# Layer 0 takes 6 of 56 gathered columns a chunk by one-hot matmuls, and layer 1's pick loop holds 9 picks instead of 18

### What does this kernel compute?

```python
# layer 0
m = relu(node_feat[src] + edge_feat)
neigh = segment_sum(m, dst)
out = (1.0 + eps) * node_feat + neigh
# layer 1
cos = sum(norm_h[src] * norm_h[dst], axis=-1)
e = beta * cos
p = exp(e - segment_max(e, dst)[dst])
out = segment_sum(feat[src] * p[:, None], dst) / segment_sum(p, dst)
# x = layernorm(x + layer(x)) after each; layers 2 and 3 follow
```

### What was edited?

In layer 0, from chunk 2 on, GpSimd gathers 50 columns and TensorE picks 6. The picks of chunk c are issued among the interleaved steps of chunk c, VectorE multiplies and reduces each, and makes 4 one-hots and a mask per chunk. The pick keys, which were made after layer 0, are made before it, and the table is split in three bf16 parts in chunk 0. In layer 1 TensorE's loop holds 9 picks and has no back-edge hint, and one-hots are made in halves of 5 and 4 picks, in two tiles (8 instructions for 9 picks instead of 4). The single-column matmul of the histogram goes to bank 3 instead of bank 7.

```diff
+KP0 = 6
+SLOTS0 = ((0, 3, 5, 8, 10, 13), (0, 1, 2, 3, 4, 5))
-KH1 = KP1 // 2
-SPREAD1 = ((0,), (), (1,), (), (2,), (), (3,), (), ())
+HALF1 = (0, 5, SB1)
+SPREAD1 = ((0, 1, (2, 3)), (), (), (), (1, 0, (0, 1)), (1, 0, (2, 3)), (), (), (1, 1, (0, 1)))
...
-        def beside0(c, src_steps, dst_steps):
-            if c < 7:
-                for _ in range(16):
+        def beside0(c, src_steps, dst_steps, ahead=None, behind=None):
+            asked, pick = iter(()), 0
+            for t in range(16 if c < 7 else 6):
+                now = range(pick, pick + 1) if c >= 2 and t in SLOTS0[c >= 7] else range(0)
+                pick += len(now)
+                if ahead:
+                    for k in now:
+                        ahead(c, k)
+                if c < 7:
                     next(src_steps)
-            else:
-                for _ in range(6):
+                else:
                     next(dst_steps, None)
                     next(src_steps, None)
+                if behind:
+                    for k in asked:
+                        behind(c, k)
+                asked = now
+            return asked
...
-            for j in range(C):
+            for j in range(C if c < 2 else C - KP0):
...
         def layer0_t(e, src_steps, dst_steps):
+            def pick(c, k):
+                r = KP0 * (c - 2) + k
+                if r == 0:
+                    e.wait_ge(z0["parts"], 1)
+                if k == 0:
+                    e.wait_ge(z0["oh"], c - 1)
+                if r >= 2:
+                    e.wait_ge(z0["ev"], r - 1)
+                for g in range(PG):
+                    for p in range(3):
+                        n0, n = GROUPS[g]
+                        x_ = e.matmul(ps[6 + r % 2][:, 0:32 * n], OH0[g][:, 128 * k:128 * k + 128],
+                                      QS0[p][:, 32 * n0:32 * (n0 + n)],
+                                      start=g == 0 and p == 0, stop=g == PG - 1 and p == 2)
+                x_.then_inc(z0["pk"], 1)
+
+            rows_t(e, kg, q_kf)
             for c in range(NCH):
-                beside0(c, src_steps, dst_steps)
+                beside0(c, src_steps, dst_steps, ahead=pick)
...
         def layer0_v(e, vc, src_steps, dst_steps):
+            def ready(c):
...
+                for g in range(PG):
+                    x_ = e.tensor_scalar(OH0[g], KB0, ramp[:, g:g + 1], None, ALU.is_equal)
+                x_.then_inc(z0["oh"], 1)
+                e.tensor_tensor(M50[:, :, :], hpb[:, j0:j0 + KP0, None].to_broadcast([128, KP0, PH]),
+                                iot[:, None, 0:PH].to_broadcast([128, KP0, PH]), ALU.is_equal).then_inc(z0["m5"], 1)
+
+            def summed(c, k):
+                r = KP0 * (c - 2) + k
+                if k == 0:
+                    e.wait_ge(z0["m5"], c - 1)
+                    e.wait_ge(z0["relu"], c - 1)
+                e.wait_ge(z0["pk"], r + 1)
+                e.tensor_tensor(PT0[r % 2], ps[6 + r % 2][:, 0:32 * PH].rearrange("p (h f) -> p h f", h=PH),
+                                M50[:, k, :, None].to_broadcast([128, PH, 32]), ALU.mult).then_inc(z0["ev"], 1)
+                e.wait_ge(z0["ev"], r + 1)
+                e.tensor_reduce(G0[c % 2][:, C - KP0 + k, :], PT0[r % 2].rearrange("p h f -> p f h"),
+                                AXX, ALU.add).then_inc(z0["red"], 1)
...
+            pick_keys_v(e, vc)
             for c in range(NCH):
                 s = c % 2
-                beside0(c, src_steps, dst_steps)
+                asked = beside0(c, src_steps, dst_steps, behind=summed)
                 if c:
                     scan(c - 1)
                     e.wait_ge(z0["scan"], c)
+                for k in asked:
+                    summed(c, k)
+                if c == 0:
+                    parts()
+                ready(c + 1)
+                if c >= 2:
+                    e.wait_ge(z0["red"], KP0 * (c - 1))
...
         def layer1_t(e):
-            with nc.Fori(0, 2 * NCH, engines=[e.engine], hint_back_edge=True, head_slot={e.engine: 0}) as i:
-                for k in range(KH1):
-                    if k % SB1 == 0:
-                        e.wait_ge(z1["oh"], i * (NB1 // 2) + k // SB1 + 1)
-                    e.wait_ge(z1["red"], i * KH1 + RED0 + k - 2)
+            with nc.Fori(0, NB1 * NCH, engines=[e.engine], head_slot={e.engine: 0}) as i:
+                for k in range(SB1):
+                    h = int(k >= HALF1[1])
+                    if k == HALF1[h]:
+                        e.wait_ge(z1["oh"], i * 2 + h + 1)
+                    e.wait_ge(z1["red"], i * SB1 + RED0 + k - 2)
...
-                    x_ = e.tensor_scalar(OH1[m % 2][:, g, :], KB1[m % 2][:, :], ramp[:, g:g + 1], None, ALU.is_equal)
+                    x_ = e.tensor_scalar(OH1[h][:, g, :], KB1[m % 2][:, 128 * HALF1[h]:128 * HALF1[h + 1]],
+                                         ramp[:, g:g + 1], None, ALU.is_equal)
```

More of the change, by code:

```diff
@@ L247, in program @@
             q_ktb = [sb(ph, f"qktb{i}", [128, 128], F16) for i in range(2)]
+            q_g, q_kf = (t_[:, :, :].rearrange("p a b -> p (a b)")[:, 0:J] for t_ in O0)
+            rest0 = p4[:, :, :].rearrange("p a b -> p (a b)").bitcast(F32)[:, 5472:6272]
+            idle0 = WR[:, :, :, :].rearrange("p a b c -> p (a b c)")
+            KB0 = rest0[:, 0:64 * KP0].bitcast(F16)
+            OH0 = [idle0[:, 64 * KP0 * g:64 * KP0 * (g + 1)].bitcast(BF16) for g in range(PG - 1)]
+            OH0.append(rest0[:, 64 * KP0:128 * KP0].bitcast(BF16))
+            QS0 = [RX[:, :, :].rearrange("p a b -> p (a b)")[:, 16 * NC * p:16 * NC * (p + 1)].bitcast(BF16) for p in range(2)]
+            QS0.append(sb(ph, "qs0", [128, NC * 32], BF16))
+            M50 = sb(ph, "l0m5", [128, KP0, PH], BF16)
+            PT0 = [t_[:, :, :].rearrange("p a b -> p (a b)")[:, 64 * H:64 * H + 32 * PH].rearrange("p (h f) -> p h f", h=PH)
+                   for t_ in (nd, nd2)]
         l0.close()
         bgs.close()
-        q_g, q_kf = (p4[:, :, :].rearrange("p a b -> p (a b)").bitcast(F32)[:, J * i:J * i + J] for i in range(2))
         with ExitStack() as ph:
@@ L266, in program @@
             KB1 = [sb(ph, f"l1kb{i}", [128, SB1 * 128], F16) for i in range(2)]
-            OH1 = [sb(ph, f"l1oh{i}", [128, PG, SB1 * 128], BF16) for i in range(2)]
+            OH1 = [sb(ph, f"l1oh{i}", [128, PG, 128 * (HALF1[i + 1] - HALF1[i])], BF16) for i in range(2)]
             M51 = [sb(ph, f"l1m5{i}", [128, KP1, PH], BF16) for i in range(2)]
@@ L365, in program @@
         ln = Named(sem, "norm", "var root")
-        z0 = Named(sem, "l0", "g0 g1 e0 e1 added relu mask scan lay o0 o1")
+        z0 = Named(sem, "l0", "g0 g1 e0 e1 added relu mask scan lay o0 o1 kb oh pk ev red m5 parts")
         z1 = Named(sem, "l1", "sq root tab hat tabd hatd g0 g1 k0 starts sl lays fm filled score ev em av spread prod scan lay "
@@ L375, in program @@
                               "nmm masks xc xt xts pq",
-                   z0.over(g0=16 * C * 14, g1=16 * C * 14, e0=16 * 14, e1=16 * 14, added=NCH, relu=NCH, mask=NCH, scan=NCH,
+                   z0.over(g0=16 * (C * 14 - KP0 * 13), g1=16 * (C * 14 - KP0 * 13), e0=16 * 14, e1=16 * 14, added=NCH, relu=NCH, mask=NCH, scan=NCH,
                            lay=NCH, o0=16 * 14, o1=16 * 14)
@@ L380, in program @@
                              o0=16 * 14, o1=16 * 14, cells=NCH, celld=32 * NCH, lastT=2, fa=1, fea=1, fb=1, feb=1,
-                             carry=2, carryT=2, oh=NB1 * NCH, pk=KP1 * NCH, pev=KP1 * NCH, red=RED0 + KP1 * NCH, m5=NCH))
+                             carry=2, carryT=2, oh=2 * NB1 * NCH, pk=KP1 * NCH, pev=KP1 * NCH, red=RED0 + KP1 * NCH, m5=NCH))
         z3.sems["g2"], z3.base["g2"] = z1.over(sent0=16 * 784)[0]
@@ L550, in histogram_v @@
             e.wait_ge(r["base"], 1)
-            a = vc.up(e.tensor_copy(b.rs[:, 0:1], ps[bank2][:, 0:1]).then_inc(vc.sem, 1))
+            a = vc.up(e.tensor_copy(b.rs[:, 0:1], ps[bank2][:, 64:65]).then_inc(vc.sem, 1))
             e.wait_ge(vc.sem, a)
@@ L566, in histogram_t @@
             e.wait_ge(r["cnted"], 2)
-            e.matmul(ps[bank2][:, 0:1], slt[:, :], b.ex[:, NC:NC + 1], start=True, stop=True).then_inc(r["base"], 1)
+            e.matmul(ps[bank2][:, 64:65], slt[:, :], b.ex[:, NC:NC + 1], start=True, stop=True).then_inc(r["base"], 1)
             yield
@@ L923, in rank_src_v @@
         def rank_src_v(e, vc):
-            yield from histogram_v(e, vc, rb, B, lobs, hibs, cs, firsts, 2, 7)
+            yield from histogram_v(e, vc, rb, B, lobs, hibs, cs, firsts, 2, 3)
             yield from places_v(e, vc, rb, B, lobs, hibs, poss, (4, 5, 0, 1))
         def rank_src_t(e):
-            yield from histogram_t(e, rb, B, 2, 7)
+            yield from histogram_t(e, rb, B, 2, 3)
             yield from places_t(e, rb, B, firsts, 2, (4, 5, 0, 1))
@@ L941, in count_dst_v @@
         def count_dst_v(e, vc):
-            yield from histogram_v(e, vc, rd, BD, lobd, hibd, cnt, first, 3, 7)
```

(95 more changed lines are left out.)

### What does the profiler show before the change?

One profiled execution on the slowest core, in us unless ns is written; L12 is line 12 of the kernel. 1 busy time (PEld: TensorE's weight loads), 2 busy tenths in 40 slices (PEclk: granted clock), 3 DMA queues, 4 the chain that ended last, 5 costly groups with the idle time before them and its releaser, 6 DMA issues. The chain is left out here.

```text
span 22608.5 us, 159637 instructions
## 1 busy us (share of the span) xinstructions
PE 11784.0 (52%) x59357; PEld 6802.5 (30%) x59357; DVE 10591.5 (47%) x16496; ACT 2676.6 (12%) x3339; POOL 10664.1 (47%) x10775
## 2 busy tenths in 40 slices
PE   1356626666664410003666566665666566656666
PEld 1256513333331100002333333332333333333333
DVE  2346534555543023333555455554555455545555
ACT  0122210000000000000111111111111111111111
POOL 4656644444445567775444344434443444434443
PEclk9999997888886555556777677777777677767777
DMA  5112120101110122221111111111111111111111
GB/s 147 33 49 58 50 35 25 30 26 26 26 26 21 66 82 67 71 69 33 44 44 43 35 43 41 44 46 33 44 44 46 33 44 43 44 35 43 42 44 45
DMA packets 690149, 1029.62 MB, mean 46 GB/s; under 512 B 265054, under 2 KB 539019, under 8 KB 664699
## 3 DMA queue, kind: packets, MB, share of 16 engines
q1 hardware_dynamic: 324155, 763.42, 9.7%
q0 software_dynamic: 344384, 236.12, 6.4%
q10 hardware_dynamic: 21216, 25.94, 0.3%
HBM read 587.57 MB, written 479.53 MB: 47 GB/s over the span
## 5 line engine op out<-in xcount | busy, mean ns | idle before, releaser
L1892 PE MATMUL ps<-qs,oh 128*128 128x384 bf16 (+1 forms) x33600 | 6488.2, 348 | 3934.7 <-issue 2690.3
L1778 POOL DMA_INDIRECT l3g<-TQ,srcs x5040 | 4763.0, 945 | 6462.6 <-DVE psv L2071 4700.4
L1892 PEld LDWEIGHTS ps<-qs,oh 128*128 128x128 bf16 x33600 | 3343.0, 101 | 7068.3 <-issue 3548.9
L2057 DVE TENSOR_TENSOR pt<-ps,l3m 128x416 f32<-128x416 f32 x2800 | 1633.4, 583 | 5399.4 <-remote 3645.8
L1180 PE MATMUL ps<-qs,l1oh 128*128 128x396 bf16 (+1 forms) x12096 | 2587.3, 380 | 1337.8 <-issue 994.9
L2062 DVE TENSOR_REDUCE l3g<-pt 128x32 f32<-128x416 f32 x2800 | 2421.3, 865 | 95.9
L1083 POOL DMA_INDIRECT T<-p,poss x1568 | 1542.0, 983 | 1913.4 <-DVE p L1263 1412.9
L962 POOL DMA_INDIRECT l0g<-T,srcs x1568 | 1703.1, 1086 | 1317.3 <-ACT p L1016 634.2
L1180 PEld LDWEIGHTS ps<-qs,l1oh 128*128 128x128 bf16 x12096 | 1277.0, 107 | 2647.8 <-issue 1336.6
L1688 POOL DMA_INDIRECT l2g<-Y,t x1568 | 1675.8, 1069 | 808.6 <-issue 475.3
L1292 DVE TENSOR_TENSOR nd<-ps,l1m 128x429 f32<-128x429 f32 x1008 | 606.7, 602 | 1855.0 <-remote 1235.1
(11 more groups left out here) (389 smaller groups left out, 10908.7 us busy)
## 6 DMA issues: line engine op xcount, KB each, us to landing
W<-l3o SPq DMA_DIRECT2D x140, 1792.0 KB, 5.7
kb<-KG SPq DMA_DIRECT2D x280, 320.0 KB
l3g<-TQ,srcs POOLq DMA_INDIRECT x5040
l3t<-AT SPq DMA_DIRECT2D x140, 448.0 KB
bLB<-KT SPq DMA_DIRECT2D x112, 448.0 KB
Y<-yb SPq DMA_DIRECT2D x49, 1024.0 KB
l1kb<-KG SPq DMA_DIRECT2D x112, 288.0 KB
W<-l1o SPq DMA_DIRECT2D x28, 952.0 KB
```

The source lines that it names most:

```text
L1778: e.indirect_dma_start(G3[s][:, j, :], None, TQ, bass.IndirectOffsetOnAxis(ap=srcs[:, c * C + j:c * C + j + 1], axis=0)).then_inc(z3[f"g{s ...
L1892: x_ = e.matmul(ps[k % 3][:, 0:32 * n], OH[k // SB][:, g, 128 * (k % SB):128 * (k % SB) + 128], QS[:, p, 32 * n0:32 * (n0 + n)], start=g = ...
L2057: e.tensor_tensor(PT[r % 3][:, :, :], bank(r), M5[r // KP % 2][:, r % KP, :, None].to_broadcast([128, PH, 32]), ALU.mult).then_inc(z3["ev" ...
```

### What were the times without the change?

| what | us |
|---|---|
| median of 3 executions | 22692.95 (22650.47 to 22746.03) |
| the profiled execution, its own time | 22610.22 |
| its span | 22608.5 |
| layer 0: first gather to last relu, start times | 203.2 to 3028.2 |
| layer 1: first to last pick matmul, start times | 3169.2 to 6987.2 |

### What was expected?

It took layer 0 as bound by interleaved rank work and layer 1's large holes as VectorE's. Layer 0 longer by about 190 us gave 22,693 + 190 + 30 = about 22,910 us, shaded to 22,850 us; range 22,300 to 23,100 us.

### Did it help?

Change in run time: +0.92%.

The changed kernel takes 22,910.04 us (median of 10 runs, 22,882.57 to 22,930.41) against 22,698.1 us for the kernel before (10 runs): a ratio of 1.0092, 95% interval 1.0078 to 1.0106, about 210 us slower. The profiled execution took 22,935.2 us with a span of 22,933.4 us.

The account below looks back on a forecast made before the run.

Parts of the forecast that it names:

- The price lies on VectorE: Layer 0's rank steps: a pick's multiply and reduce take 0.58 + 0.87 = 1.45 us on VectorE, six 8.7 us.
- TensorE's 72 matmuls a chunk are about 12 us of work: Layer 0: 72 new TensorE matmuls a chunk add about 12 us of work and unrolled code, partly beside VectorE's work.
- The chunks that interleave rank steps get 14 us longer each: Layer 0: each of roughly 19 chunks with rank steps was taken to grow by 14 us.
- Six fewer gathers only lengthen an idle time in the rank chunks and save 60 us elsewhere: Layer 0: GpSimd only idles longer in rank chunks; seven chunks where gathers end last gain about 8 us each, 60 us.
- Layer 0's picks cost 265 us: Layer 0: 14 us for each of 19 chunks with rank steps, 265 us in all.
- Making the keys earlier saves 15 us: End of layer 0: keys leave the path between the last store and the row fix, saving 15 us.
- Layer 1's holes belong to VectorE's unrolled code and a shorter TensorE loop leaves them: Layer 1: VectorE's 7.67 and 23.44 us holes, once a chunk at fixed places of its unrolled code, stay.
- the halves cost 30 us: Layer 1: half-sized one-hots cost some 30 us more.
- The strongest way to the other side: Layer 1: TensorE's long loop delays VectorE; 9 picks win 430 us, giving 22,450 us; faster by over 0.5% had 0.30.
- The shading from 22,910 to 22,850 us for matmuls that hide: Whole kernel: the summed forecast of about 22,910 us was lowered to 22,850 us for matmuls that hide.

### Why the prediction had the right total and two wrong terms

The forecast was 22,850 us with a sum of 22,910 us, and the time is 22,910 us. The total came out by luck, because two errors cancelled: leaving the gathers out was worth 266 us and not 60 us, and the picks cost 449 us and not 265 us.

The main cause of the loss is TensorE's array time for the new picks. A pick of 12 matmuls with 384 or 416 columns holds TensorE 3.86 us at the lower clock level, in the same queue as the histogram and rank matmuls, on which ScalarE's copies and VectorE's steps wait. VectorE's wait for the rank matmuls' results in layer 0 grew from 401 to 620 us. Cut to 32 columns each, with the same instruction count and VectorE's work unchanged, the pick holds TensorE 0.34 us and the kernel goes from 1.0092 to 0.9992 of the time before: 227 us, more than the whole loss of about 210 us.

- *The price lies on VectorE: 8.7 us for six multiplies and reduces a chunk, TensorE's part is partly beside it.* This is the step that failed. With the two operations cut by 1.13 us a pick, 176 us in all, the ratio was 1.0088 instead of 1.0092, and 0.9990 instead of 0.9992 with picks of 32 columns: 5 to 9 us, within the intervals. VectorE's wait for TensorE grew by 165 us instead. The two durations themselves were right (0.59 and 0.91 us measured, 0.58 and 0.87 us taken).
- *TensorE's 72 matmuls a chunk are about 12 us of work.* That term was half its size: six picks are 23 us. The estimate used the full clock, because the page's clock row read 9 over layer 0. The row misled. TensorE worked at the lower level there, as the rows behind this list show.
- *The chunks that interleave rank steps get 14 us longer each.* The traces show 17.6 us (105.7 to 123.3), near enough, for the wrong reason.
- *Six fewer gathers only lengthen an idle time in the rank chunks and save 60 us elsewhere.* Also wrong: with those gathers left out and nothing in their place the ratio was 0.9883, 266 us (213 to 320). The traces put 155 us of that into layer 0: 72 us over the first seven intervals, 4.0 us in each of the 18 chunks with rank steps, some 8 us in the last two. So gathers that end early seem to cost still; how, no run shows. VectorE waited for gathers only four times in layer 0 of before, 172.6 us in all, and not in seven chunks as the step took it.
- *Layer 0's picks cost 265 us.* The saved gathers put the start at 0.9883, and layer 0's change alone ended at 1.0081: the price is 449 us, give or take some 65 us by the two intervals and without the 16 us of the earlier keys. The runs divide it: 227 us for the columns, 98 us for 22 of 24 TensorE instructions a pick, 5 to 9 us for VectorE's two operations; some 115 us stay open, more or less by the same noise (one-hots, masks, key loads, the waits themselves), as nothing was tried on them.
- *Making the keys earlier saves 15 us.* The traces show 16 us between the last relu and layer 1's first pick.
- *Layer 1's holes belong to VectorE's unrolled code and a shorter TensorE loop leaves them; the halves cost 30 us.* Holes of 10.20 and 23.43 us still stand before two picks of a chunk, and layer 1's part of the ratio was 0.0011, 25 us, within the noise. The strongest way to the other side, that the long loop delays VectorE and a short one wins 430 us, did not happen. That the holes are VectorE's code being supplied is argued from their places and was not shown.
- *The shading from 22,910 to 22,850 us for matmuls that hide* moved the forecast away from the result. Some did hide: of 21 us of a chunk's pick time taken away, 13.5 us came back.

How the clock row misled: in the changed kernel, layer 0's first pick (first line) and its third (second line) are both shown at a granted clock of 1.00, the number behind the counts of matmuls and weight loads. Yet the 12 matmuls of the first took 3.88 us and those of the third 2.05 us. The first stands ahead of the first recorded change of the clock, at 432.7 us.

```profile
428.40:432.30 3.90, 3.88 (x12) 1.60 (x12) 1.00 0.41 152
444.05:446.10 2.05, 2.05 (x12) 1.09 (x12) 1.00 0.10 16
```

In the kernel before, layer 1's first 12 pick matmuls took 4.18 us and the next 25 took 4.20 us, again both shown at 1.00:

```profile
3169.20:3173.40 4.20, 4.18 (x12) 1.83 (x13) 1.00 0.13 7
3174.00:3178.20 4.20, 4.20 (x25) 2.25 (x23) 1.00 0.19 25
```

Within layer 0 the float32 rank matmul tells the level. It took 422 ns in the changed kernel at 0.50 (1960 to 1990 us, first line), 382 ns at 1.00 (1262.2 to 1265.5 us, second line), and 422 ns in the kernel before, where 1.00 is shown (1500 to 2500 us, third line). So TensorE worked at the 1.2 GHz level there too.

```profile
L633 PE MATMUL psv<-bCs,bAT 128*128 128x49 f32 x26 | 8.2, 422 | 0.0
L633 PE MATMUL ps<-bCs,bAT 128*128 128x49 f32 x11 | 3.4, 382 | 0.0
L621 PE MATMUL ps<-bCs,bAT 128*128 128x49 f32 x812 | 256.5, 422 | 0.0
```

The bf16 rank matmul on bAH and bAL does not tell it: 277 ns before, and 279 and 273 ns in the same two stretches of the changed kernel. The Trainium skill, "TensorE: Matmul & The Clock Gate", in its part on the clock gate, says that the lower rate is the default and activity releases it. By that rule, layer 0 of before starts at the lower level too; the 422 ns agree.

### What carries over to other kernels?

Before moving gathers to matmuls beside other work, find the in-order queue that the other work's chain passes through and add the new work there, priced at both levels of the clock: here 3.86 us a pick on TensorE's queue, or 1.99 us at the upper level, while VectorE's 1.5 us a pick cost next to nothing. A busy share of 60% on that engine was no room, because the chain ran through it. To bound what such a change can win, leave the replaced work out and put nothing in its place: it gave 266 us here, so any pick that makes the kernel longer by over 1.7 us (266 / 156) loses, and the picks cost 2.9 us each (449 / 156).

### What did the runs show of the hardware that was not expected?

A granted clock of 1.00 in a stretch before the first recorded change is no evidence of the full rate: 12 pick matmuls took 3.88 us there and 2.05 us at a later 1.00. Check the time of wide matmuls, or columns over time. The bf16 rank matmuls on bAH and bAL, of 49 columns, took 273 to 279 ns at either level and cannot tell.

156 indirect DMAs on an engine that waited 634.2 us cost 266 us by the medians, 1.7 us each (1.4 to 2.1 by the interval), no less than the 1.39 us that each kept GpSimd (1.086 us, and 484.1 us of short pauses over 1,568); the traces show 155 us of it. And 3,432 TensorE instructions of a straight program (22 in each of 156 picks) cost 98 us, about 29 ns each, of which array time explains at most 47 us; the intervals leave the rest near nothing.
